# Silu seeds in PSUM, gated bases moved to the output stretch, and the last half-batch normalised on VectorE

## The diff under test

- The silu of the convolution is written by ScalarE into four PSUM banks, in pieces of 128x512 in place of 128x1024, inside the staged stretch (`seed`). The state products are added on top of it in PSUM by TensorE, each with 32 rows of weights in place of 128. VectorE's separate add (L1202) is gone: the gate reads PSUM.
- The projection gets two banks that alternate; the router's last three products and one transpose bank get banks that are free by then, so that they wait for no reader.
- The bases are made per half-batch (128x512), and GpSimd begins them only after state_ready, between the powers of the staged stretch. The two small operations ahead of each power go from GpSimd to VectorE.
- On ScalarE the order in the staged loop is seed, normalisation, modulation, router silu. The last half-batch's normalisation and modulation are done by VectorE.
- SyncE's store of the last normalised half waits for VectorE's normalisation (not shown).

```diff
@@ -259,8 +260,13 @@
         tr_bank = bank[0:2]
         xz_bank = bank[2:6]
         y_bank, small_bank = bank[6], bank[7]
-        sc_bank, out_bank, tr3_bank, router_bank = bank[2:4], bank[4], (bank[0], bank[7]), (bank[1], bank[6])
+        QC = 2 * CH
+        sc_bank, out_bank, tr3_bank, router_bank = bank[2:6], bank[6:8], bank[0], bank[1]
+        router_bank = [router_bank] * (UNITS - 3) + [sc_bank[0], sc_bank[1], sc_bank[2]]
+        tr3_bank = [tr3_bank] * (UNITS - 2) + [out_bank[0], tr3_bank]
         logit_bank, other_bank = bank[5], bank[6]
+        y_pair = y[:, :, :, :].rearrange("p a m t -> p a (m t)").rearrange(
+            "p a (q m t) -> p a q m t", q=2, m=M)
         ptr_bank, slot_bank, ffn_bank, eout_bank = bank[0], (bank[1], bank[7]), bank[1:4], bank[4]
         ptr_first = (bank[0], bank[4], bank[5], bank[6])
         scatter_bank = bank[5:8] + bank[1:4] + [bank[0], bank[4]]
...
@@ -410,12 +423,11 @@
                     pool.tensor_tensor(hs[:, b, tiles], hs[:, b, tiles], per_row(shift_a, b, HALF), ALU.add
                                        ).then_inc(h_ready, 1)
 
-            def base(b):
-
-                pool.wait_ge(xn_ready, 2 * (b + 1))
-                pool.wait_ge(gates_ready, 1)
-                order.after(pool.tensor_tensor(hs[:, b], hs[:, b], per_row(gates, b, STEPS), ALU.mult))
-                pool.tensor_tensor(hs[:, b], hs[:, b], xs[:, b], ALU.add).then_inc(base_ready, 1)
+            def base(n):
+
+                b, tiles = n // 2, slice((n % 2) * HALF, (n % 2 + 1) * HALF)
+                order.after(pool.tensor_tensor(hs[:, b, tiles], hs[:, b, tiles], per_row(gates, b, HALF), ALU.mult))
+                pool.tensor_tensor(hs[:, b, tiles], hs[:, b, tiles], xs[:, b, tiles], ALU.add).then_inc(base_ready, 1)
 
             modulated(0)
             power(0, 1, 0, STEPS, FIRST_VAR[1])
@@ -429,20 +441,6 @@
                     power(0, 3, 0, STEPS, FIRST_VAR[3])
                 if b + 1 < B:
                     modulated(b + 1)
...
             pool.wait_ge(xz_mm, 8 * B)
             pool.iota(token_of[:, :, :], pattern=[[1, STEPS], [STEPS, CH]], base=0, channel_multiplier=0,
                       allow_small_or_imprecise_dtypes=True).then_inc(const_ready, 1)
@@ -453,9 +451,22 @@
             pool.affine_select(out=next_half[:, :], in_=next_half[:, :], compare_op=ALU.not_equal,
                                fill=1.0, base=-E, pattern=[[-1, P]], channel_multiplier=1
                                ).then_inc(const_ready, 1)
-            for n in range(2, UNITS):
+
+            def third_power(n):
+
+                b, j0 = n // 2, (n % 2) * HALF
+                pool.wait_ge(moments_ready, B + n)
+                power(2, b, j0, HALF)
+
+            pool.wait_ge(xn_ready, 2 * B)
+            pool.wait_ge(gates_ready, 1)
+            pool.wait_ge(state_ready, 1)
+            base(0)
+            base(1)
+            for n in range(UNITS):
                 third_power(n)
-
+                if n + 2 < UNITS:
+                    base(n + 2)
 
             pool.wait_ge(slots_ready, 1)
             pool.wait_ge(stored[0], 16 * B)
@@ -500,9 +511,16 @@
                     act.activation(xn_t[:, b % 2, hf * HALF:(hf + 1) * HALF, :], tr_bank[hf][:, :],
                                    ACT.Identity, scale=gamma, bias=beta).then_inc(xnt_ready, 1)
 
-            def silu_conv(b, m):
-                act.wait_ge(conv_done, 2 * b + m + 1)
-                act.activation(conv[:, m, b], conv[:, m, b], ACT.Silu).then_inc(silu_done, 1)
+            def seed(n):
+
+                b, hf = n // 2, n % 2
+                act.wait_ge(conv_done, 2 * (b + 1))
+                for i in range(2):
+                    q = 2 * hf + i
+                    if b > 0:
+                        act.wait_ge(y_ready, 2 * (n - 2) + i + 1)
+                    act.activation(sc_bank[q][:, :].rearrange("p (m t) -> p m t", m=M),
+                                   conv[:, :, b, q * QC:(q + 1) * QC], ACT.Silu).then_inc(silu_done, 1)
 
             def power_step(r, k):
 
@@ -584,12 +602,10 @@
                             "p (r t) -> p r t", r=2), ACT.Copy).then_inc(pow_ready, 1)
                     if b + 1 < B and k == 1:
                         transposed(b + 1)
-                    if b == B - 1:
-                        silu_conv(k // M, k % M)
-
-            for b in range(2, B):
-                for m in range(M):
-                    silu_conv(b, m)
+
+            act.wait_ge(xz_read, 8 * B)
+            seed(0)
+            seed(1)
 
             def third_norm(k):
 
@@ -606,33 +622,28 @@
                 act.wait_ge(tr3_done, k + 1)
                 if k >= 2:
                     act.wait_ge(router_mm, k - 1)
-                act.activation(h2_t[:, hf, :], tr3_bank[hf][:, :], ACT.Identity, scale=mod_b[:, 1, b:b + 1],
+                act.activation(h2_t[:, hf, :], tr3_bank[k][:, :], ACT.Identity, scale=mod_b[:, 1, b:b + 1],
                                bias=mod_b[:, 0, b:b + 1]).then_inc(h2_ready, 1)
 
             def router_silu(k):
                 b, hf = k // 2, k % 2
                 act.wait_ge(router_mm, k + 1)
-                act.wait_ge(base_ready, B)
+                act.wait_ge(base_ready, 2 * (b + 1))
                 in_token_order = routed[:, b].rearrange("p (c j) -> p j c", j=STEPS)
                 act.activation(in_token_order[:, hf * HALF:(hf + 1) * HALF, :],
-                               router_bank[hf][:, :].rearrange("p (j c) -> p j c", c=CH), ACT.Silu
+                               router_bank[k][:, :].rearrange("p (j c) -> p j c", c=CH), ACT.Silu
                                ).then_inc(routed_ready, 1)
 
 
-            for n in range(1, UNITS):
+            for n in range(1, UNITS + 4):
+                if n + 1 < UNITS:
+                    seed(n + 1)
+                if 0 <= n - 2 < UNITS - 1:
+                    third_norm(n - 2)
+                if 0 <= n - 3 < UNITS - 1:
+                    second_modulation(n - 3)
                 if n >= 4:
                     router_silu(n - 4)
...
 
             act.wait_ge(max_ready, 1)
             act.wait_ge(index_ready, 1)
@@ -858,60 +869,71 @@
 
             def normalised(k):
 
-                pe.wait_ge(xhat3_ready, k + 1)
-                if k >= 2:
-                    pe.wait_ge(h2_ready, k - 1)
+                if k < UNITS - 1:
+                    pe.wait_ge(xhat3_ready, k + 1)
+                else:
+                    pe.wait_ge(last_norm_ready, 1)
+                if k == UNITS - 2:
+                    pe.wait_ge(x1_ready, UNITS - 1)
+                elif k == UNITS - 1:
+                    pe.wait_ge(h2_ready, UNITS - 2)
+                elif k >= 1:
+                    pe.wait_ge(h2_ready, k)
                 for j in range(HALF):
-                    ins = pe.transpose(tr3_bank[k % 2][:, j * P:(j + 1) * P], xhat3[:, k % 2, j, :], ident[:, :])
+                    ins = pe.transpose(tr3_bank[k][:, j * P:(j + 1) * P], xhat3[:, k % 2, j, :], ident[:, :])
                 ins.then_inc(tr3_done, 1)
 
             def router(k):
 
-                pe.wait_ge(h2_ready, k + 1)
+                if k < UNITS - 1:
+                    pe.wait_ge(h2_ready, k + 1)
+                else:
+                    pe.wait_ge(last_h2_ready, 1)
                 pe.wait_ge(in_r1, 16)
-                if k >= 2:
-                    pe.wait_ge(routed_ready, k - 1)
-                pe.matmul(router_bank[k % 2][:, :], r1[:, :], h2_t[:, k % 2, :], start=True, stop=True
+                if 1 <= k < UNITS - 3:
+                    pe.wait_ge(routed_ready, k)
+                pe.matmul(router_bank[k][:, :], r1[:, :], h2_t[:, k % 2, :], start=True, stop=True
                           ).then_inc(router_mm, 1)
 
-            for n in range(UNITS + 1):
+            def states_out(n):
+
+                b, hf = n // 2, n % 2
+                if n == 0:
+                    pe.wait_ge(state_ready, 1)
+                pe.wait_ge(silu_done, 2 * (n + 1))
+                for k in range(2):
+                    for m in range(M):
+                        for i in range(2):
+                            q = 2 * hf + i
+                            rows = slice(32 * q, 32 * (q + 1))
+                            ins = pe.matmul(sc_bank[q][:, m * QC + k * CH:m * QC + (k + 1) * CH],
+                                            c_block[rows, 2 * q + k, m * P:(m + 1) * P], y1[rows, b, :],
+                                            start=False, stop=True, skip_group_check=True)
+                ins.then_inc(sc_mm, 1)
+
+            def project(k1):
+
+                b = k1 // 2
+                pe.wait_ge(y_ready, 2 * (k1 + 1))
+                pe.wait_ge(wout_ready, B)
+                if k1 >= 2:
+                    pe.wait_ge(x1_ready, k1 - 1)
+                for k in range(HALF):
+                    for m in range(M):
+                        ins = pe.matmul(out_bank[k1 % 2][:, k * D:(k + 1) * D],
```

(104 more changed lines are left out.)

## The computation

```python
h = layernorm(x) * (1 + ca) + sa
xn = layernorm(h) * gamma + beta
u, z = split(xn @ W_in.T)                       # 256 channels each
xc = silu(causal_conv(u, 4 taps) + conv_b)
state_t = state_{t-1} @ A.T + u_t @ Bm.T        # 16 states
y_t = (xc_t + state_t @ Cm) * sigmoid(z_t)
x = x + ga * (h + y @ W_out.T)                  # ga: per batch and feature
h2 = layernorm(x) * (1 + cb) + sb
logits = silu(h2 @ router_w1) @ router_w2       # per batch: top 32 tokens of each expert
x = x + gb * experts(h2, logits)                # silu(h @ w1) * (h @ w2) @ w3, scattered back
```

## The kernel as it stood

| | before |
|---|---|
| median of 3 executions | 237.34 us |
| profiled execution | 234.17 us, span 232.3 us |
| mean granted TensorE clock | 0.875 of full speed |
| busy TensorE matmul / VectorE | 168.7 us (73%) / 169.8 us (73%) |
| busy ScalarE / GpSimd | 111.0 us (48%) / 118.9 us (51%) |
| chain that ended last, by engine | VectorE 35%, TensorE 33%, GpSimd 18%, issue 6%, DMA 4%, ScalarE 2% |

### Profiler output for the unedited kernel

One profiled execution on the slowest core, in us unless ns is written; L12 is line 12 of the kernel. 1 busy time (PEld: TensorE's weight loads), 2 busy tenths in 40 slices (PEclk: granted clock), 3 DMA queues, 4 the chain that ended last, 5 costly groups with the idle time before them and its releaser, 6 DMA issues.

```text
span 232.3 us, 4093 instructions
## 1 busy us (share of the span) xinstructions
PE 168.7 (73%) x1430; PEld 123.6 (53%) x1430; DVE 169.8 (73%) x407; ACT 111.0 (48%) x243; POOL 118.9 (51%) x135
## 2 busy tenths in 40 slices
PE   0961794980699984048899999765038599999995
PEld 0630451520454661024799988520024599999994
DVE  4999986985986899996899999712969556341062
ACT  2564496990475952104705667783332164553200
POOL 4589479979255069990036563510037775323300
PEclk9997699997589996555999999979656889999999
DMA  5979300000000000000001121120001636600054
GB/s 173 375 188 257 111 1 0 3 0 1 0 0 1 3 0 0 0 0 0 3 0 45 52 88 47 52 84 3 0 11 45 181 104 185 204 3 4 3 196 168
DMA packets 12196, 15.04 MB, mean 65 GB/s; under 512 B 2193, under 2 KB 9105, under 8 KB 12177
## 3 DMA queue, kind: packets, MB, share of 16 engines
q1 hardware_dynamic: 11664, 13.75, 18.3%
q0 software_dynamic: 512, 1.05, 2.0%
HBM read 10.59 MB, written 4.19 MB: 64 GB/s over the span
## 4 chain that ended last, share of the span: by engine, by line
DVE 35%; PE 33%; POOL 18%; issue 6%; DMA 4%; ACT 2%; SPq 1%; POOLq 0%; ACTq 0%; DVEq 0%
PE bank L981 9%; DVE xn L1070 6%; PE bank L1000 6%; DVE wout_g L1154 5%; POOL rstd L364 5%; DVE conv L1087 4%; DVE st L1054 4%; PE bank L966 3%; POOL gate_z L464 3%; PE bank L874 3%; PE bank L887 2%; PE bank L903 2%; DMA xs<-in_x 2%; POOL hs L410 2%; DMA gate_z<-norm_rows,slot_row 2%
## 5 line engine op out<-in xcount | busy, mean ns | idle before, releaser
L1087 DVE SCALAR_TENSOR_TENSOR conv<-u,vec,conv 128x1024 f32<-128x1024 f32 x24 | 38.6, 1610 | 2.2 <-ACT conv L565 1.7
L464 POOL DMA_INDIRECT gate_z<-norm_rows,slot_row x16 | 17.3, 1081 | 24.4 <-DVE slot_row L1267 19.8
L364 POOL TENSOR_TENSOR rstd<-var,minus_half 128x8 f32<-128x8 f32 (+1 forms) x16 | 22.1, 1383 | 7.9 <-DVE var L1062 7.0
L1070 DVE TENSOR_SCALAR xn<-hs,neg_mean,rstd 128x128 f32<-128x128 f32 x32 | 17.7, 624 | 7.5 <-POOL rstd L364 7.5
L981 PE MATMUL bank<-gate_z,conv 128*128 128x128 bf16 x384 | 21.9, 219 | 0.0
L981 PEld LDWEIGHTS bank<-gate_z,conv 128*128 128x128 bf16 x384 | 21.6, 98 | 0.2 <-issue 0.2
L482 ACT ACTIVATE xhat<-hs,neg_shift,rstd 128x128 f32<-128x128 f32 x32 | 13.2, 482 | 17.3 <-POOL neg_shift L367 17.3
L830 PE MATMUL bank<-xn_t,win_t 128*128 128x512 f32 x32 | 19.2, 710 | 0.2 <-ACT conv L565 0.2
L802 PE MATMUL bank<-xn_t,win_t 128*128 128x512 f32 x32 | 18.7, 690 | 0.0
L788 PE MATMUL bank<-ident,xn 128*128 128x128 f32 x32 | 6.8, 360 | 16.1 <-DVE xn L1070 16.1
L577 ACT ACTIVATE gate_z<-bank 128x512 f32<-128x512 f32 x16 | 9.2, 596 | 19.5 <-PE bank L830 19.5
(11 more groups left out here) (203 smaller groups left out, 392.1 us busy)
## 6 DMA issues: line engine op xcount, KB each, us to landing
experts<-in_w SPq DMA_DIRECT2D x48, 128.0 KB, 3.0
norm_rows<-xhat SPq DMA_DIRECT2D x8, 256.0 KB, 2.0
out<-hs SPq DMA_DIRECT2D x7, 256.0 KB, 2.5
xs<-in_x SPq DMA_DIRECT2D x3, 512.0 KB, 5.8
xs<-in_x SPq DMA_DIRECT2D x2, 256.0 KB, 3.6
y<-in_w_mod SPq DMA_DIRECT2D x1, 384.0 KB, 4.2
win_t<-in_w_in_t SPq DMA_DIRECT2D x1, 256.0 KB, 6.0
gate_z<-norm_rows,slot_row POOLq DMA_INDIRECT x16, 2.6
```

The costliest lines, as they stand in the source:

```text
L364: ins = pool.tensor_tensor(r, var[:, kind, b, j0:j0 + n], minus_half[:, 0:n], ALU.pow)
L464: pool.indirect_dma_start(out=picked[:, t // B, t % B, :], out_offset=None, in_=norm_rows, in_offset=bass.IndirectOffsetOnAxis(ap=slot_row ...
L1070: ins = dve.tensor_scalar(xn[:, j, :], hs[:, b, j, :], neg_mean[:, 1, b, j:j + 1], rstd[:, 1, b, j:j + 1], ALU.add, ALU.mult)
L1087: dve.scalar_tensor_tensor(out=acc, in0=u[:, m, HALO - s:HALO - s + STEPS, :], scalar=conv_w[:, CONV_TAPS * (m + 1) - 1 - s:CONV_TAPS * (m ...
```

## Expected

Bounds: VectorE's chain of waits ahead of state_ready, slowed while GpSimd makes the bases, and the staged stretch with TensorE busy 42.9 of 47.7 us. Sum: 237.3 - 15 - 4 = 218 us, with 211 to 226 holding it 8 times in 10.

## On the chip

The kernel now needs 10.2% less time.

After the change the kernel takes 212.35 us (median of 4 executions, 212.13 to 212.74); the kernel before took 236.74 us (median of 4, 234.59 to 237.86). The ratio is 0.898, with a 95% interval of 0.891 to 0.905: 10% faster. The profiled execution took 212.17 us with a span of 210.4, against 234.17 and 232.3 before.

The account below looks back on a forecast made before the run.

Parts of the forecast that it names:

- taps and W_out products ahead of the states: Ahead of state_ready: with bases begun only afterwards, taps take 1.27 us and each wout_g product about 0.22 us.
- two taps: Ahead of state_ready on VectorE: two convolution taps, 6.75 us beside the bases, save 4.2 us.
- the eight products of W_out with the gates: Ahead of state_ready on VectorE: eight wout_g products at about 0.22 us each save some 10 us.
- a third tap: Ahead of state_ready on VectorE: one more convolution tap saves about 2 us.
- about 15: Stretch ahead of state_ready: states ready about 15 us sooner, near 96 us in place of 111.3.
- The staged stretch: From 47.7 us, period falling little, shorter tail, 1 us lost to bases: net 2 to 5 us less, say 4.
- The tail: End of the staged stretch: freed banks and the last normalisation on VectorE shorten it by some 3 us.
- The bases were to cost 1 us: Staged stretch: GpSimd's bases now fall into it and lose 1 us, mostly at the last tap.
- TensorE keeps its products: Staged stretch: TensorE, busy 42.9 of 47.7 us, keeps its products, so the period falls little.
- The strongest way to the other side: Staged stretch: bases slow gate and residual adds, giving back 19 us; GpSimd paces: about 240 us; slower by over 1%: 0.03.

## Afterwards

### Why the prediction was right, and where it was short

The main cause of the 10%, and of 17.8 of the 21.9 us between the two traces, is that GpSimd no longer makes the residual's bases while VectorE runs the convolution taps and the small steps of the scan. The time from the copy of the scan's input to the ready states fell from 31.35 to 13.56 us, with the same 26 VectorE instructions. With passes of the same inputs and size added back in that place, their results read by nobody, the kernel took 230.11 us in place of 212.35: 17.8 us for nothing but their running at that time, 16.5 of them ahead of the states and 2.2 behind, where TensorE's clock stayed low for longer (that the sum is again 17.8 is chance). Eight passes in the same place that only write cost nothing (212.76 us).

The prediction said that taps and W_out products ahead of the states would fall to their undisturbed price. They did, term by term: two taps saved 4.2 us (predicted 4.2), the eight products of W_out with the gates 10.6 (some 10), a third tap 2.0 (about 2). Together they measured 16.7 us; the prediction had rounded its three terms down to "about 15", and left out what makes up the rest of the 17.8: TensorE's granted clock in this stretch rose from 0.67 to 1.00 (2.4 GHz throughout), so that 16 small products of the scan, for one, took 1.06 us in place of 1.88. Before the change TensorE was busy for 17.2 of 31.4 us there, after it for 12.5 of 13.6.

The staged stretch was to give about 4 us; it gave 4.6 (47.77 to 43.14). The split was partly off. The tail, from the last residual add to the logits, was predicted to shorten by some 3 us and went from 11.88 to 8.82, but not for the reasons given alone. With the last half-batch left to ScalarE it was 10.23, so 1.4 us of the 3.1 are VectorE's. Some 0.6 can be TensorE's clock, which the prediction did not count: 0.86 there before, 1.00 after, and with the bases moved alone the old tail took 11.32 us at 1.00. That the free banks and the new order make up the other 1.1 is argued, not shown.

The bases were to cost 1 us, mostly at the last tap. With all half-size bases put back into GpSimd's old place, so that 11 of 16 passes ran ahead of the states, the staged stretch was 0.9 us shorter, so the size fits; but the last tap was not slowed (1.30 us). What waits instead is VectorE's small `neg_mean`, 563 ns on average against 157 for its neighbour, an operation of the same shape.

"TensorE keeps its products" was wrong: with 32 rows of weights in place of 128, the 16 instructions of a half-batch's state products took 1.16 us in place of 1.95. That the stretch came out near 4 us is therefore partly luck: neither the shorter products nor the clock, which fell during them and made the first projection 1.7 us longer, stood in the sum. The instructions of the products alternate between two row groups and two banks, so that they may overlap more; that this is the reason for their shorter time was not tried by itself. The Trainium skill, page "TensorEngine Tiling (Array Packing)", Key Properties, says that tiles can load weights and multiply in parallel; the trace agrees as far as it goes: a single instruction takes about as long as before (270 ns, 275 with 128 rows), yet 16 of them pass in 1.16 us in place of 1.95.

The strongest way to the other side, that the moved bases would slow the gate and the residual adds as they had slowed the taps, did not come about: on average they took 677 and 683 ns, 684 and 680 before the change. For the gate this was tested less often than the averages suggest. Only its first four ran beside bases, at 0.67 us each; the other twelve began when no base ran, mostly just behind the `neg_mean` that had waited for one. The residual adds read one tile and PSUM, before the change as after it; six of the eight ran beside a base, at 0.67 to 0.69 us. For the gate the danger was real. With the bases moved alone, the gate still reading two tiles, its first two took 3.12 us, its average was 934 ns, GpSimd paced the staged stretch at 5.2 us a half-batch, that stretch grew to 52.95 us, and the kernel stopped at 222.76. The rest of the change is what makes the move pay, in all; that it is the gate's single tile input and the two small operations per half-batch that leave GpSimd is argued from these rows, as neither was tried by itself. So the parts don't add: the move gives 17.8 us and takes back 5.2 by itself, and in the whole change that loss is gone.

Of the 5.6 us by which 218 was too high, 2.8 are the first stretch and 0.6 the staged one. Most of the rest is the starting point: 237.3 was the median, while the profiled execution whose rows made the terms took 234.17, just under the others of the kernel before (234.59 to 237.86). The 0.9 us by which the part ahead of the scan's copy grew go the other way.

What a VectorE operation with two tile inputs pays goes with the length of one GpSimd pass, not with the bytes that GpSimd moves in all. With the bases in their old place, but each pass cut in two (1.27 us in place of 2.4), the time to the states fell from 31.35 to 22.41 us and the kernel to 228.12 us. A tap took 2.15 us there, 3.23 beside full passes, 1.27 alone: it paid 0.9 us for passes of 1.27 and 2.0 for passes of 2.4. GpSimd waits as well: of its half passes, some took 2.13 to 2.25 us for 1.27 of work. The Trainium skill, page "SBUF — State Buffer", Who interferes with whom, says that a VectorE instruction with two SBUF inputs contends with a GpSimd instruction that reads SBUF but not with one that only writes, and that the shared ports are held for the whole instruction; the runs here agree on the reading and the writing passes (230.11 and 212.76 us) and on the wait that shrinks with the pass.

### What to carry to other kernels

Where a GpSimd pass over tiles runs beside a chain of short VectorE steps, compare the duration of one shape with and without it in the trace; if it grows by most of a pass, move the pass to where VectorE reads PSUM, or at least cut it into shorter instructions (3% here, with nothing else changed). Before such work is moved into a pipelined stretch, add up the new engine's period there: the move alone gave back 5.2 of its 17.8 us in the stretch that it moved into. And undo a part with its size as well as its place: the run that put the bases back at half size measured half the effect.

### What the runs showed of the hardware

- A VectorE operation on 128x4 elements with a single tile input also waits for a GpSimd pass. The timeline of the kernel after: the pass ends at 111.75 and the operation, 0.17 us without a pass beside it, at 111.78. The statistics passes just ahead of it, which also read one tile, don't wait: four took 0.87 us beside a pass (from 109.62) and without one (from 102.19).

```profile
110.48 1.27 POOL L430 TENSOR_TENSOR hs<-hs,xs 128x512 f32<-128x512 f32 x1
...
110.94 0.84 DVE L1243 TENSOR_SCALAR neg_mean<-mean_var 128x4 f32<-128x4 f32 x1
```

- Short operations pay most: six 128x128 products of 0.21 us each took 9.80 us beside full passes, during which four passes began; one or two got through at each change of pass. The longest of the eight took 2.43 us, the shortest 0.28.
- In the kernel after, TensorE's granted clock falls while the 32-row state products of the first two half-batches run: 1.00 up to 95.2 us, 0.57 from 95.2 to 96.0, 0.50 from 96.0 to 101.4, which is 1.2 GHz in place of 2.4, and 1.00 again from 102.4 on. The first projection falls into it and took 3.79 us, nearly twice the 2.05 of the next. With the bases put back and with the writing passes the clock fell to 0.50 in the same place, with the last half-batch left to ScalarE a little later, inside the first projection (3.51 us); with the reading passes it was at 0.50 before the products began. The kernel before and the one with the bases moved alone, whose products have 128 rows, stayed at 1.00 there (2.05 us for their first projection). The first projection alone is 1.7 us longer by it; what brings it on was not tried.

```profile
97.64 3.79 PE L923 MATMUL bank<-wout_g,y 128*128 128x128 f32 x16
...
102.80 2.05 PE L923 MATMUL bank<-wout_g,y 128*128 128x128 f32 x16
```
